# Chunk-end decay on the keys by ScalarE, two running states without scaled copies, and the key transpose behind the projections

## The chip, the cores and the metric

One core of one Trainium2 chip. The metric is the device time of one launch in microseconds (us), the median of several runs; one further execution was profiled. PE is TensorE, DVE VectorE, ACT ScalarE, POOL GpSimd, SP SyncE.

## What is computed

The input x has 4 sequences of 1024 tokens, 256 wide: 4096 tokens, 32 tiles of 128. After a layer norm, two branches are added to x: a gated linear attention block with its own MLP, and a mixture of 8 experts of which each token takes 2. The change lies in the attention, which works in chunks of 64 tokens with 4 heads (32 key columns and 64 value columns each):

```python
b = jnp.cumsum(g, axis=3)                       # log decay inside a chunk
qe = q * jnp.exp(b) * scale
A = jnp.einsum('bhncd,bhnsd->bhncs', qe, k * jnp.exp(-b))
A = jnp.where(mask, A, 0.0)
o_intra = jnp.einsum('bhncs,bhnsd->bhncd', A, v)
def step(S, xs):
    qe_c, k_c, v_c, b_c = xs
    blast = b_c[:, :, -1, :]
    o_inter = jnp.einsum('bhcd,bhde->bhce', qe_c, S)
    kd = k_c * jnp.exp(blast[:, :, None, :] - b_c)
    S_new = S * jnp.exp(blast)[..., None] + jnp.einsum('bhcd,bhce->bhde', kd, v_c)
    return (S_new, o_inter)
```

Behind it come a norm per head, a gate, the output projection Wo, a residual, a norm, and the MLP. The experts take the layer-normed input.

## The kernel before

The program has two phases. Until about 317 us the attention runs over the 32 tiles; the experts and the MLP, which follow, start while the last tiles run. The change touches the first phase alone.

Each engine has its own instruction stream, written out by hand, with a `body(h, q, i)` that is called for i = 0, 1, 2, ...; engines meet only through counting semaphores. In one body five tiles are at work: the tile i (norm), i-1 (transpose of the normed rows), a = i-2 (projections), b = i-3 (attention), c = i-4 (gate and Wo), d = i-5 (norm of the result). Bodies 0 to 7 stand alone, with the preparation of weights between them, bodies 8 to 31 run in a loop that holds 8 bodies, and the last ones are mixed with the steps of the second phase. An engine executes its stream strictly in the order in which it is written.

The order of one body, by engine, with the names used below:

- PE: KT, the transpose of ke of tile b into PSUM bank 4 (L1365); the projections of tile a, 128 columns wide, for the gate, q, k and the router (lines 1373 to 1379, recorded at L1342 to L1344); A, the scores ke by qbd of tile b (L1388); M, the keys ken by the values, one product per chunk and head (L1394); t1, the transpose of xr (L1401); vg, the projections to values and gate, 512 columns wide (L1409, recorded at L1342 to L1344); t2, the transpose of og of tile c (L1415); o, the two products for the output (L1424 with the states sts, L1428 with the masked scores `at`); Wo (L1437).
- ACT: ken, the copy of KT's result to SBUF (L747); sq of x2 with its sum (L750); au, e1, le, the log-sigmoid of the gate (L757 to L762); xn, xh; v_sb, the values (L776); oh, called ogT_h in the profile, the copy of t2's result (L780); eg, gs1 (L784, L787; gs1 appears as gs); eb and enb, the exponentials of the decays (L791, L793); sq of the output (L797), n_sb, sig.
- DVE: ss, xr (L982), rh, x2 (L992, x in the profile), nmr, gs, bn_stats, og1; sts of chunk 0 (L1017); s2e; `at`, the masked scores (L1028); the first state step (L1033); mu, ve; sts of chunk 1 (L1047); scores; the second state step (L1055); gl; fac (L1061); bs, the running sum (L1065); the low part of oh (L1068); xl; qe (L1086); ke (L1089).
- POOL: rhp, r2, og (L554), b_sb, sd, xs, qbd (L576; qe spread over the heads).

ke is the key times exp(-b). The state `tst` therefore is kept in a scale in which the decay at a chunk's end is put on later: `fac` carries the factor from one tile's last chunk to the next, `sts` holds for each chunk the state times its factor, and `o` reads `sts`:

```python
v.tensor_scalar(sts[:, 0, :], tst[:], fac[:], None, ALU.mult)
v.scalar_tensor_tensor(tst[:], tst[:], fac[:], bank[4][:, 0:dv], ALU.mult, ALU.add)
v.tensor_scalar(sts[:, 1, :], tst[:], eb[:, bp, CH - 1:CH], None, ALU.mult)
v.scalar_tensor_tensor(tst[:], tst[:], eb[:, bp, CH - 1:CH], bank[3][:, NH * CH:NH * CH + dv], ALU.mult, ALU.add)
v.tensor_tensor(fac[:], eb[:, bp, P - 1:P], keep[:, bass.ds(b.i + 1, 1)], ALU.mult)
```

## Time and profile before

| | |
|---|---|
| median of 3 runs | 911.25 us (908.29 to 913.69) |
| the profiled execution | 908.54 us, span 906.8 us |
| mean granted TensorE clock | 0.976 |
| one tile in the loop | 22 of 25 intervals between two ken are 6.6 to 7.2 us, most of them 6.85; three are 9.4 to 9.7 |
| the first phase | to about 317 us |

A row of the timeline gives the start and the duration of an instruction in us, the engine, the line, the operation, the tiles it writes and reads, and in brackets how long the engine was idle before it and what released it, where that was more than a little. Matmul rows with the same line and shape are merged, and their ends are modelled.

### The profile page before, as it was taken

How to read it: one execution, taken by the hardware profiler on the slowest of the kernel's cores; microseconds unless marked ns; L12 is line 12 of the kernel's file. 1: busy time of each engine (PE TensorE's matmuls, PEld its weight loads, DVE VectorE, ACT ScalarE, POOL GpSimd, SP SyncE). 2: the span in 40 equal slices, each digit the busy share in tenths (PEclk: the TensorE clock that was granted, in tenths of full speed). 3: DMA queues.
4: the chain of work that ended last, by engine and by line, in shares of the span. 5: the costliest groups of instructions: out<-in, count | busy, mean ns of one | idle time of the engine just before them, and what ended most of it. 6: DMA issues, size and time to landing. Idle time of an engine off the chain costs nothing.

```text
span 906.8 us, 27156 instructions
## 1 busy us (share of the span) xinstructions
PE 831.4 (92%) x8679; PEld 701.2 (77%) x8680; DVE 627.8 (69%) x1577; ACT 536.6 (59%) x1190; POOL 517.4 (57%) x660
## 2 busy tenths in 40 slices
PE   2788999989978698999998999999999999999995
PEld 1456766767647586999997888888888888888995
DVE  4899989989886799999996444444444444445783
ACT  2567878878755464666666555455555555555663
POOL 3356767867641148787716355555555555554663
PEclk9899999999997899999999999999999999999998
DMA  6042222224310416555432222222222222222310
GB/s 190 30 134 73 83 79 76 70 70 131 118 42 25 146 25 159 146 146 135 132 54 59 44 48 45 46 44 43 45 46 46 46 46 46 46 46 37 49 33 4
DMA packets 55040, 65.38 MB, mean 72 GB/s; under 512 B 9632, under 2 KB 50112, under 8 KB 54960
## 3 DMA queue, kind: packets, MB, share of 16 engines
q0 software_dynamic: 20064, 22.05, 15.2%
q1 hardware_dynamic: 34192, 41.54, 14.3%
q8 instruction: 42, 0.69, 0.3%
q10 hardware_dynamic: 704, 0.79, 0.3%
q14 instruction: 38, 0.31, 0.1%
HBM read 38.91 MB, written 26.35 MB: 72 GB/s over the span
## 4 chain that ended last, share of the span: by engine, by line
PE 60%; issue 15%; POOL 12%; DVE 8%; ACT 2%; DMA 1%; POOLq 0%; SPq 0%; DVEq 0%; ACTq 0%
PE bank L1342 18%; PE bank L1343 18%; PE bank L1344 18%; POOL rhp L544 3%; PE bank L1500 3%; POOL qbd L576 2%; POOL og L554 2%; POOL xs L571 2%; DVE hid L1266 1%; PE bank L1557 1%; PE bank L1556 1%; POOL b_sb L560 1%; DVE pm L919 1%; DVE hT_l L1244 1%; DMA fnw_sb<-in_fnw 1%
## 5 line engine op out<-in xcount | busy, mean ns | idle before, releaser
L1342 PE MATMUL bank<-xT_h,wall 128*128 128x256 f16 x1034 | 283.5, 274 | 10.2 <-DVE hid L1266 10.2
L1344 PE MATMUL bank<-xT_h,wall 128*128 128x256 f16 x1034 | 283.6, 274 | 0.0
L1343 PE MATMUL bank<-xT_l,wall 128*128 128x256 f16 x1034 | 283.5, 274 | 0.0
L1266 DVE SCALAR_TENSOR_TENSOR hid<-bank,usc,sg 128x512 f32<-128x512 f32 (+1 forms) x120 | 82.9, 691 | 131.4 <-PE bank L1344 93.2
L1342 PE MATMUL bank<-wall,hT_h 128*128 (+1 forms) x515 | 141.0, 274 | 0.5 <-DVE hT_h L1248 0.5
L1343 PE MATMUL bank<-wall,hT_h 128*128 (+1 forms) x515 | 140.9, 274 | 0.0
L1344 PE MATMUL bank<-wall,hT_l 128*128 (+1 forms) x515 | 140.8, 273 | 0.0
L681 POOL DMA_INDIRECT out_x<-yo,ids x71 | 113.4, 1597 | 32.6 <-issue 30.9
L1342 PEld LDWEIGHTS bank<-xT_h,wall 128*128 (+1 forms) x1034 | 101.8, 98 | 22.6 <-DVE hid L1266 11.1
L835 ACT ACTIVATE hT_h<-hid 128x512 f16<-128x512 f32 (+1 forms) x168 | 99.4, 592 | 28.0 <-DVE hid L1266 26.7
L1343 PEld LDWEIGHTS bank<-xT_l,wall 128*128 (+1 forms) x1034 | 101.8, 98 | 12.3
L1344 PEld LDWEIGHTS bank<-xT_h,wall 128*128 (+1 forms) x1034 | 101.7, 98 | 12.3
L872 ACT ACTIVATE sg<-bank,usc 128x512 f32<-128x512 f32 (+1 forms) x80 | 51.2, 640 | 79.5 <-PE bank L1344 76.0
L1255 DVE SCALAR_TENSOR_TENSOR xT_l<-bank,xT_h 128x512 f16<-128x512 f32 (+1 forms) x56 | 36.3, 649 | 80.1 <-ACT xT_h L858 79.5
L649 POOL DMA_INDIRECT xg<-rows,idg x71 | 78.0, 1098 | 23.5 <-issue 22.6
L692 POOL DMA_INDIRECT meta<-pairs,slot_i x64 | 72.3, 1129 | 19.5 <-issue 19.5
L646 POOL COPY usc<-ext 128x2 f32 x40 | 16.7, 419 | 114.2 <-DVE hid L1266 113.5
L1244 DVE TENSOR_TENSOR hT_l<-hid,hT_h 128x512 f16<-128x512 f32 (+1 forms) x112 | 71.5, 638 | 0.0
L852 ACT ACTIVATE yo<-bank,ysc 128x256 f32<-128x256 f32 x71 | 30.3, 471 | 64.0 <-PE bank L1557 64.0
L544 POOL TENSOR_TENSOR rhp<-rh,half 128x4 f32<-128x4 f32 x32 | 32.5, 1016 | 48.5 <-DVE rh L986 48.4
L1342 PEld LDWEIGHTS bank<-wall,hT_h 128*128 128x128 f16 x515 | 50.7, 98 | 6.8 <-issue 0.7
L1344 PEld LDWEIGHTS bank<-wall,hT_l 128*128 128x128 f16 x515 | 50.6, 98 | 6.0
(267 smaller groups left out, 2149.2 us busy)
## 6 DMA issues: line engine op xcount, KB each, us to landing
stage_u<-in_wup SPq DMA_DIRECT2D x9, 1408.0 KB, 6.5
stage_d<-in_wdn SPq DMA_DIRECT2D x9, 512.0 KB
xin<-in_x SPq DMA_DIRECT2D x32, 128.0 KB, 2.1
rows<-xr SPq DMA_DIRECT2D x32, 128.0 KB, 1.9
rows<-n_sb SPq DMA_DIRECT2D x32, 128.0 KB, 1.7
out_x<-b_sb SPq DMA_DIRECT2D x32, 128.0 KB, 1.8
xg<-rows SPq DMA_DIRECT2D x16, 256.0 KB
out_x<-yo POOLq DMA_DIRECT2D x16, 256.0 KB, 4.5
```

The lines of the kernel that those rows point to most:

```text
L544: g.tensor_tensor(rhp[:], rh[:], half[:], ALU.pow).then_inc(sem("rhp_ready"), 1)
L649: g.indirect_dma_start(out=xg[:, x_.q, a, :], out_offset=None, in_=rows, in_offset=bass.IndirectOffsetOnAxis(ap=idg[:, x_.q, a:a + 1], axi ...
L681: g.indirect_dma_start(out=out, out_offset=bass.IndirectOffsetOnAxis(ap=ids[:, w.q, a:a + 1], axis=0), in_=yo[:, w.q, a, :], in_offset=Non ...
L692: g.indirect_dma_start(out=meta, out_offset=bass.IndirectOffsetOnAxis(ap=slot_i[:, m_, k:k + 1], axis=0), in_=pairs[:, m_, k, :], in_offse ...
L835: s.activation(hT_h[:, m_.q, 2 * n:2 * n + 2, 0:w], hid[:, g_, 0:2 * w].rearrange("p (c n) -> p c n", c=2), ACT.Copy).then_inc(sem("hth_re ...
L872: s.activation(sg[:, g_, 0:2 * w], gb[:, 0:2 * w], ACT.Silu, scale=gs_).then_inc(sem("sg_ready"), 1)
L1244: v.tensor_tensor(hT_l[:, m_.q, 2 * n:2 * n + 2, 0:w], hid[:, g_, 0:2 * w].rearrange("p (c n) -> p c n", c=2), hT_h[:, m_.q, 2 * n:2 * n + ...
L1255: v.scalar_tensor_tensor(xT_l[:, q, :, 0:w], bank[0][:, 0:2 * w].rearrange("p (k n) -> p k n", k=KD), XS, xT_h[:, q, :, 0:w], ALU.mult, AL ...
L1266: v.scalar_tensor_tensor(hid[:, g_, 0:2 * w], vb[:, 0:2 * w], vs, sg[:, g_, 0:2 * w], ALU.mult, ALU.mult).then_inc(sem("h_ready"), 1)
L1342: m.matmul(outp, hi, whi, start=first, stop=False, skip_group_check=True)
L1343: m.matmul(outp, hi, wlo, start=False, stop=False, skip_group_check=True)
L1344: return m.matmul(outp, lo, whi, start=False, stop=last, skip_group_check=True)
```

## The change

The decay of a chunk's end goes onto the keys: two new ACT copies write `kd`, the 64 tokens of each chunk of ke times eb of the chunk's last token (for the second chunk times fac, which also clears the state at the end of a sequence). KT transposes kd instead of ke, so the states come out in the scale in which `o` reads them: s0 for a tile's first chunk, in two buffers, s1 for its second. sts and tst go, and with them two DVE instructions; the two state steps stay, one at each old place. fac gets two columns and moves from the end of tile b's steps to the place between eb and qe of tile a. On PE, KT moves from ahead of the projections to behind them; on ACT, ken moves from the head of the body to behind au, and the two copies of kd take its old place. The semaphore of the state steps counts 2 per tile instead of 5.

```diff
--- before.py
+++ after.py
@@ -224,9 +224,10 @@
         gs = over("gs", [P, 2, DV])
         at = over("at", [P, NH, CH])
         ken = over("ken", [P, 2, P])
-        tst = over("tst", [P, dv])
-        fac = over("fac", [P, 1])
-        sts = over("sts", [P, 2, dv])
+        fac = over("fac", [P, 2])
+        s0 = over("s0", [P, 2, dv])
+        s1 = over("s1", [P, dv])
+        kd = over("kd", [P, P])
         sq = over("sq", [P, DV])
         ss = over("ss", [P, NH])
         rh = over("rh", [P, NH])
@@ -493,7 +494,7 @@
             g.memset(smask[:], 1.0).then_inc(sem("cst"), 1)
             g.memset(hmask[:], 0.0).then_inc(sem("cst"), 1)
             g.memset(keep[:], 1.0).then_inc(sem("cst"), 1)
-            g.memset(tst[:], 0.0).then_inc(sem("cst"), 1)
+            g.memset(s0[:], 0.0).then_inc(sem("cst"), 1)
             g.memset(fac[:], 0.0).then_inc(sem("cst"), 1)
             g.memset(zm[:], 1.0).then_inc(sem("cst"), 1)
             g.memset(half[:], -0.5).then_inc(sem("cst"), 1)
@@ -742,9 +743,11 @@
                 lp, ap, bp, cp, dp = l.q % 2, a.q % 2, b.q % 2, c.q % 2, d.q % 2
                 if B:
 
-                    act.wait_ge(sem("kt_done"), b.i + 1)
-                    wait(act, sem("m_done"), b.i - 1)
-                    s.activation(ken[:, bp, :], bank[4][:, P:2 * P], ACT.Copy).then_inc(sem("ken_ready"), 1)
+                    act.wait_ge(sem("ke_ready"), b.i + 1)
+                    act.wait_ge(sem("fac_ready"), b.i + 1)
+                    wait(act, sem("kt_done"), b.i)
+                    s.activation(kd[:, 0:CH], ke[:, bp, 0:CH], ACT.Copy, scale=eb[:, bp, CH - 1:CH]).then_inc(sem("kd_ready"), 1)
+                    s.activation(kd[:, CH:P], ke[:, bp, CH:P], ACT.Copy, scale=fac[:, bp:bp + 1]).then_inc(sem("kd_ready"), 1)
                 if 0 <= i - 5 < NT and part in (None, 0):
                     act.wait_ge(sem("x2_ready"), d.i + 1)
                     s.activation(sq2[:], x2[:, dp, :], ACT.Square, accum_out=s2[:, dp:dp + 1]).then_inc(sem("s2_ready"), 1)
@@ -755,6 +758,12 @@
                         act.wait_ge(sem("sc_cols"), 3)
                         act.wait_ge(sem("weights_late"), 16 * 5)
                     s.activation(au[:], bank[1][:, 0:P], ACT.Abs, bias=bgk[:], scale=ew3[:, 0:1]).then_inc(sem("au_ready"), 1)
+                if B:
+
+                    act.wait_ge(sem("kt_done"), b.i + 1)
+                    wait(act, sem("m_done"), b.i - 1)
+                    s.activation(ken[:, bp, :], bank[4][:, P:2 * P], ACT.Copy).then_inc(sem("ken_ready"), 1)
+                if A:
                     act.wait_ge(sem("au_ready"), a.i + 1)
                     s.activation(e1[:], au[:], ACT.Exp, scale=-1.0).then_inc(sem("e1_ready"), 1)
                     act.wait_ge(sem("e1_ready"), a.i + 1)
@@ -787,7 +796,7 @@
                     s.activation(gs1[:], eg[:], ACT.Ln, bias=ones[:, 0:1]).then_inc(sem("lg_ready"), 1)
                 if A:
                     act.wait_ge(sem("bs_ready"), a.i + 1)
-                    wait(act, sem("st_steps"), 5 * (a.i - 1))
+                    wait(act, sem("st_steps"), 2 * (a.i - 1))
                     s.activation(eb[:, ap, :], bs[:], ACT.Exp, scale=GSCALE).then_inc(sem("eb_ready"), 1)
                     wait(act, sem("ke_ready"), a.i)
                     s.activation(enb[:], bs[:], ACT.Exp, scale=-GSCALE).then_inc(sem("enb_ready"), 1)
@@ -1009,12 +1018,6 @@
                     wait(dve, sem("og_ready"), c.i)
                     v.tensor_tensor(og1[:].rearrange("p (h e) -> p h e", h=NH), bank[5][:, 0:DV].rearrange("p (h e) -> p h e", h=NH),
                                     rep(rhp[:], 2, dv), ALU.mult).then_inc(sem("og1_ready"), 1)
-                if B:
-
-                    n = sem("st_steps")
-                    wait(dve, sem("o_done"), b.i)
-                    wait(dve, n, 5 * b.i)
-                    v.tensor_scalar(sts[:, 0, :], tst[:], fac[:], None, ALU.mult).then_inc(n, 1)
                 if 0 <= i - 5 < NT and part in (None, i - NT - 3):
                     dve.wait_ge(sem("s2_ready"), d.i + 1)
                     wait(dve, sem("r2_ready"), d.i - 1)
@@ -1029,8 +1032,9 @@
                 if S:
                     v.bn_aggr(mv[:, q % 2, :], st[:]).then_inc(k, 1)
                 if B:
-                    dve.wait_ge(n, 5 * b.i + 1)
-                    v.scalar_tensor_tensor(tst[:], tst[:], fac[:], bank[4][:, 0:dv], ALU.mult, ALU.add).then_inc(n, 1)
+                    n = sem("st_steps")
+                    wait(dve, n, 2 * b.i)
+                    v.scalar_tensor_tensor(s1[:], s0[:, bp, :], eb[:, bp, CH - 1:CH], bank[4][:, 0:dv], ALU.mult, ALU.add).then_inc(n, 1)
                 if A:
 
                     dve.wait_ge(sem("qk_done"), a.i + 1)
@@ -1042,23 +1046,19 @@
                     dve.wait_ge(k, 2 * t.i + 2)
                     wait(dve, sem("sd_ready"), t.i)
                     v.tensor_scalar(ve[:, 0:1], mv[:, q % 2, 1:2], 1e-5, None, ALU.add).then_inc(sem("ve_ready"), 1)
-                if B:
-                    dve.wait_ge(n, 5 * b.i + 2)
-                    v.tensor_scalar(sts[:, 1, :], tst[:], eb[:, bp, CH - 1:CH], None, ALU.mult).then_inc(n, 1)
                 if S:
                     v.tensor_scalar(ve[:, 1:2], mv[:, q % 2, 1:2], 1.0 + 1e-6, 1e-11, ALU.mult, ALU.add).then_inc(sem("ve_ready"), 1)
                 if A:
                     v.tensor_scalar(scores[:, bass.ds(a.i, 1), :].rearrange("p o e -> p (o e)"), bank[1][:, 3 * P:3 * P + E], ew3[:, 2:3], None, ALU.mult).then_inc(sem("sc_ready"), 1)
                 if B:
 
-                    dve.wait_ge(n, 5 * b.i + 3)
-                    v.scalar_tensor_tensor(tst[:], tst[:], eb[:, bp, CH - 1:CH], bank[3][:, NH * CH:NH * CH + dv], ALU.mult, ALU.add).then_inc(n, 1)
+                    dve.wait_ge(n, 2 * b.i + 1)
+                    dve.wait_ge(sem("fac_ready"), b.i + 1)
+                    v.scalar_tensor_tensor(s0[:, 1 - bp, :], s1[:], fac[:, bp:bp + 1], bank[3][:, NH * CH:NH * CH + dv], ALU.mult, ALU.add).then_inc(n, 1)
                 if A:
                     dve.wait_ge(sem("le_ready"), a.i + 1)
                     dve.wait_ge(sem("mu_ready"), a.i + 1)
                     v.scalar_tensor_tensor(gl[:], mu[:], ew3[:, 0:1], le[:], ALU.mult, ALU.subtract).then_inc(sem("gl_ready"), 1)
-                if B:
-                    v.tensor_tensor(fac[:], eb[:, bp, P - 1:P], keep[:, bass.ds(b.i + 1, 1)], ALU.mult).then_inc(n, 1)
                 if A:
                     dve.wait_ge(sem("gl_ready"), a.i + 1)
                     wait(dve, sem("enb_ready"), a.i)
@@ -1083,6 +1083,8 @@
 
                     dve.wait_ge(sem("eb_ready"), a.i + 1)
                     wait(dve, sem("qbd_ready"), a.i - 1)
+                    wait(dve, sem("kd_ready"), 2 * (a.i - 1))
+                    v.tensor_tensor(fac[:, ap:ap + 1], eb[:, ap, P - 1:P], keep[:, bass.ds(a.i + 1, 1)], ALU.mult).then_inc(sem("fac_ready"), 1)
                     v.scalar_tensor_tensor(qe[:, ap, :], bank[1][:, P:2 * P], qsc[:], eb[:, ap, :], ALU.mult, ALU.mult).then_inc(sem("qe_ready"), 1)
                     dve.wait_ge(sem("enb_ready"), a.i + 1)
                     wait(dve, sem("kt_done"), a.i - 1)
@@ -1358,11 +1360,6 @@
                 a, b, c = l.back(1), l.back(2), l.back(3)
                 A, B, C = 0 <= i - 2 < NT, 0 <= i - 3 < NT, 0 <= i - 4 < NT
                 ap, bp, cp = a.q % 2, b.q % 2, c.q % 2
-                if B:
-
-                    pe.wait_ge(sem("ke_ready"), b.i + 1)
-                    wait(pe, sem("st_steps"), 5 * b.i)
-                    m.transpose(bank[4][:, P:2 * P], ke[:, bp, :], ident[:]).then_inc(sem("kt_done"), 1)
                 if A:
 
                     pe.wait_ge(sem("xl_ready"), a.i + 1)
@@ -1379,6 +1376,10 @@
                     ins.then_inc(sem("qk_done"), 1)
                 if B:
 
+                    pe.wait_ge(sem("kd_ready"), 2 * b.i + 2)
+                    wait(pe, sem("st_steps"), 2 * b.i)
+                    m.transpose(bank[4][:, P:2 * P], kd[:], ident[:]).then_inc(sem("kt_done"), 1)
+                    pe.wait_ge(sem("ke_ready"), b.i + 1)
                     pe.wait_ge(sem("qbd_ready"), b.i + 1)
                     wait(pe, sem("at_ready"), b.i)
                     pe.wait_ge(sem("ken_ready"), b.i + 1)
@@ -1415,13 +1416,13 @@
                         ins = m.transpose(bank[6][:, k * P:(k + 1) * P], og[:, cp, k * P:(k + 1) * P], ident[:])
                     ins.then_inc(sem("t2_done"), 1)
                 if B:
-                    pe.wait_ge(sem("st_steps"), 5 * b.i + 3)
+                    pe.wait_ge(sem("st_steps"), 2 * b.i + 1)
                     pe.wait_ge(sem("at_ready"), b.i + 1)
                     wait(pe, sem("og1_ready"), b.i)
                     for c_ in range(2):
                         t_ = slice(c_ * CH, (c_ + 1) * CH)
                         for n in range(NH):
-                            m.matmul(bank[5][t_, n * dv:(n + 1) * dv], qbd[:, bp, n, t_], sts[:, c_, :], start=n == 0, stop=False, skip_group_check=True)
+                            m.matmul(bank[5][t_, n * dv:(n + 1) * dv], qbd[:, bp, n, t_], (s0[:, bp, :], s1[:])[c_], start=n == 0, stop=False, skip_group_check=True)
                     for n in range(NH):
                         for c_ in range(2):
                             t_ = slice(c_ * CH, (c_ + 1) * CH)
@@ -1481,7 +1482,7 @@
                     pe.wait_ge(sem("ke_ready"), NT)
                     pe.wait_ge(sem("gs_ready"), NT)
                     pe.wait_ge(sem("at_ready"), NT)
-                    pe.wait_ge(sem("st_steps"), 5 * NT)
+                    pe.wait_ge(sem("st_steps"), 2 * NT)
                     pe.wait_ge(sem("up_lo"), 2)
                 ru = rd = 0
                 if DU <= i - 1 < S0:
```

## Rows read from the trace of the kernel before

**Rows 1.** Busy time by engine, one stretch of the loop; columns as in the first line.

```profile
core 0: us, PE busy (x) PEld busy (x) DVE busy (x) ACT busy (x) POOL busy (x), PEclk, DMA share, GB/s
140.00:195.00 55.00, 52.49 (x726) 37.67 (x726) 51.14 (x199) 43.50 (x132) 40.85 (x53) 1.00 0.24 77
```

**Rows 2.** Timeline of ACT over one tile of the loop.

```profile
156.40 0.42 ACT L750 ACTIVATE sq<-x 128x256 f32<-128x256 f32 x1 [0.68 <-DVE x L992]
...
156.82 0.44 ACT L757 ACTIVATE au<-bank,bgk,ew 128x128 f32<-128x128 f32 x1
...
159.10 0.47 ACT L776 ACTIVATE v_sb<-bank,ew 128x256 f32<-128x256 f32 x1 [0.31 <-PE bank L1344]
159.67 0.38 ACT L780 ACTIVATE ogT_h<-bank 128x256 fp32r<-128x256 f32 x1
159.95 0.47 ACT L784 ACTIVATE eg<-bank,neg 128x256 f32<-128x256 f32 x1
...
160.87 0.29 ACT L791 ACTIVATE eb<-bs 128x128 f32<-128x128 f32 x1
...
163.66 0.44 ACT L757 ACTIVATE au<-bank,bgk,ew 128x128 f32<-128x128 f32 x1
```

**Rows 3.** Timeline of PE over the same tile.

```profile
155.09 0.32 PE L1365 MATMUL bank<-ident,ke 128*128 128x128 f32 x1
...
156.47 0.65 PE L1388 MATMUL bank<-qbd,ke 128*64 128x256 f32 x4
...
158.47 0.38 PE L1343 MATMUL bank<-w1l,xh 128*128 128x512 f16 x1
158.69 0.38 PE L1344 MATMUL bank<-w1h,xl 128*128 128x512 f16 x1
159.19 0.44 PE L1415 MATMUL bank<-ident,og 128*128 128x128 f32 x2
```

**Rows 4.** Timeline of POOL, the same tile.

```profile
158.41 0.72 POOL L554 TENSOR_TENSOR og<-og,gs 128x256 f32<-128x256 f32 x1
...
161.62 1.04 POOL L576 TENSOR_TENSOR qbd<-qe,hmask 128x512 f32<-128x512 f32 x1 [0.38 <-DVE qe L1086]
```

**Rows 5.** Timeline of DVE, the same tile.

```profile
159.90 0.15 DVE L1061 TENSOR_TENSOR fac<-eb,keep 128x1 f32<-128x1 f32 x1
...
161.19 0.35 DVE L1086 SCALAR_TENSOR_TENSOR qe<-bank,qsc,eb 128x128 f32<-128x128 f32 x1
161.46 0.34 DVE L1089 SCALAR_TENSOR_TENSOR ke<-bank,ew,enb 128x128 f32<-128x128 f32 x1
...
162.04 0.77 DVE L982 TENSOR_SCALAR xr<-xin,mv,sd 128x256 f32<-128x256 f32 x1
...
162.80 0.41 DVE L992 TENSOR_TENSOR x<-bank,xn 128x256 f32<-128x256 f32 x1
```

**Rows 6.** Timeline of ACT, two early tiles, first and last ken of the stretch.

```profile
46.92 0.47 ACT L776 ACTIVATE v_sb<-bank,ew 128x256 f32<-128x256 f32 x1 [2.05 <-PE bank L1344]
...
50.91 0.26 ACT L747 ACTIVATE ken<-bank 128x128 f32<-128x128 f32 x1
...
76.97 0.28 ACT L747 ACTIVATE ken<-bank 128x128 f32<-128x128 f32 x1
...
256.82 0.28 ACT L747 ACTIVATE ken<-bank 128x128 f32<-128x128 f32 x1
```

**Rows 7.** Timeline of PE, the A of two early tiles.

```profile
42.31 1.12 PE L1388 MATMUL bank<-qbd,ke 128*64 128x256 f32 x4 [0.76 <-ACT ken L747]
...
51.43 0.65 PE L1388 MATMUL bank<-qbd,ke 128*64 128x256 f32 x4 [0.49 <-ACT ken L747]
```

**Rows 8.** The tile sts: engine, line, count, then duration in ns, least, median, most.

```profile
L1017 DVE TENSOR_SCALAR sts<-tst,fac x32: 238/246/248, 31.4 to 274.2; 128x64 f32<-128x64 f32 x32
L1047 DVE TENSOR_SCALAR sts<-tst,eb x32: 246/546/820, 33.1 to 275.1; 128x64 f32<-128x64 f32 x32
```

**Rows 9.** Busy time by engine and granted clock, two short stretches.

```profile
40.00:45.00 5.00, 4.24 (x44) 2.74 (x42) 3.14 (x15) 4.00 (x8) 1.75 (x2) 0.50 0.08 26
...
190.00:195.00 5.00, 3.37 (x47) 1.85 (x44) 3.06 (x13) 1.73 (x6) 1.38 (x3) 1.00 0.32 107
```

## Prediction

> **What bounds the kernel now.** I read the busy table by stages first. In the stretch from 140 to 195 us, the loop over the 128-token tiles, PE is busy 52.49 of 55 us and DVE 51.14 [rows 1]: two engines near full, so neither share says which one sets the period, and I followed one tile in the timeline, engine by engine. The period is 6.84 us, from one au to the next, 156.82 to 163.66 [rows 2].
>
> On PE [rows 3] the reader is to see one small hole. The matmuls of vg (the 128x512 ones) start 0.22 us apart, the last at 158.69, so the transposes of og (t2, L1415) could start at 158.91. They start at 159.19, just after POOL's og ends (158.41 + 0.72 = 159.13) [rows 3, 4]. So PE has 0.28 us to spare per tile: its own work is 6.84 - 0.28 = 6.56 us.
>
> On ACT [rows 2] the reader is to see a run without holes from ogT_h (159.67, the copy of t2's result) through eg and gs1 to eb (160.87), and one hole of 0.68 us ahead of sq (L750), which waits for DVE's x. On DVE [rows 5], qe starts when eb ends (161.16), at 161.19, then ke, then xr, which takes 0.77 us and ends at 162.81, just after POOL's qbd (161.62 + 1.04 = 162.66) [rows 4]; x comes behind it at 162.80. As qbd itself waits for qe, xr always meets qbd. So today's loop is: t2, ogT_h, eg, gs1, eb, qe, qbd, xr, then DVE and POOL up to og, and t2 again. The piece of it that matters below is ogT_h to the next au: 163.66 - 159.67 = 3.99 us, by qe, qbd, xr, x and sq. Today au leads to nothing on PE that is urgent: ken, which the matmuls A and M (L1388, L1394) wait for, was copied ahead of sq, and its transpose KT (L1365) stood ahead of the projections, so the whole round trip PE to ACT to PE lay under the 1.38 us from KT (155.09) to A (156.47) [rows 3].
>
> **The change part by part.**
>
> *KT behind the projections, ken behind au.* This is the edit with a price. A now waits for a ken that can't start before KT, which can't start before the projections end; and on ACT, ken stands behind au, which stands behind sq, which waits for x. That closes a new loop, A to A:
> - A to ogT_h: 159.67 - 156.47 = 3.20 us [rows 2, 3], less what t2 no longer waits for og. That is 0.28 at most; ogT_h also stands behind v_sb (159.10, 0.47 us), so I take 0.20: 3.00.
> - ogT_h to au: 3.99 as today.
> - fac put between eb and qe: 0.15 [rows 5], from 0 (if xl still held qe) to 0.15; I take 0.15, as qe starts when eb ends.
> - au to ken: au takes 0.44, and an ACT instruction that needs nothing of the one ahead starts 0.10 before that one's end (ogT_h to 160.05, eg at 159.95) [rows 2]: 0.34.
> - ken itself 0.28, and 0.26 from its end to A. Few A of the trace wait for ken; one such ken runs from 50.91 to 51.17 and its A starts at 51.43 [rows 6, 7]. I take 0.26, from 0.05 (t2 behind og, 159.13 to 159.19) up.
>
> The sum is 3.00 + 3.99 + 0.15 + 0.34 + 0.28 + 0.26 = 8.02 us against 6.84, which is 1.18 us per tile. The period holds over 25 intervals, from the ken at 76.97 to that at 256.82, three of them longer than the rest, by the ends of the unrolled loop and a late DMA [rows 6]; the loop runs through those too. So 25 x 1.18 = 29.5 us.
>
> What is queued behind A on PE: M, t1, vg, t2 and the rest of the tile, in order. What DVE does behind m_done (at, the state steps, gl, the scan) moves with A; relative to A it is no later than today, where fac, one ahead of the scan, starts 3.43 us after A [rows 3, 5]. eb comes 4.20 us after A in the new loop (3.00 and 160.87 - 159.67), so the scan is in time. og has slack too, since PE comes later.
>
> The floor of this edit is PE's own loop, if sq and au were early: PE then stands from KT's start for 0.32 (KT) to about 0.47 (au first, 0.34, begun some 0.13 after KT's start, my estimate), then ken 0.28 and 0.26: 0.86 to 1.01 us. Half of KT's 0.32 is already in the 6.56, since the next matmul starts under it. So 6.56 + 0.70 to 0.85 is 7.26 to 7.41, or 0.42 to 0.57 per tile.
>
> *kd on ACT (two scaled copies of 128x64).* No row has this shape; nearest are ken 128x128 at 0.28 and au, with two column operands, at 0.44: 0.56 to 0.88 for both. They can start when ke ends, 161.80, and sq can't start before x ends, 163.21 [rows 5]: 1.41 us of cover, out of which ken has gone. I take nothing. If that cover went, sq and with it the loop would come later by up to 0.88 per tile. KT's wait for kd: kd is ready by about 162.7, and KT's new place is the end of the projections, 156.47 + 6.84 = 163.31; nothing there.
>
> *sts gone.* DVE loses two instructions per tile, 0.25 and 0.55 us in the median [rows 8]. Neither lies on the new loop, whose DVE pieces are qe, xr, rh and x. I take nothing; the other bound is the gain of rival 1. The two state steps keep shape and count, PE's reads of s0 and s1 are as wide as those of sts, and a wider memset at the start is hidden by the loads: nothing.
> The Trainium skill says in Perfetto Trace Analysis, section Optimizing Scalar/DVE Operations, that when DVE is saturated it may pay to move work to Scalar. DVE at 51.14 of 55 us looks saturated; by that rule the sum would be a gain of 0.80 x 25 = 20 us (an estimate from that page and the medians of sts), by the rows a loss, as the work that goes is not what PE waits for.
>
> *Outside the steady stretch.* Four tiles ahead of it are stretched by weight preparation; there the new wait costs between 0 and 1.18 each, and I take half: 2.4 us. The phase behind 317 us doesn't change.
>
> The sum: 29.5 + 2.4 = 31.9 us. The profiled execution took 908.54 us (its span 906.8), the median of the runs is 911.25 (908.29 to 913.69). 908.5 + 31.9 = 940.4; I say 940.
>
> **The rivals.**
>
> *1. Faster: DVE was the bound.* If DVE sets the period and ken is in time, up to 0.80 us per tile goes: 908.5 - 20 = 888, more likely near 895, as the start-to-start gain is smaller than the durations. For it: 93% busy, and sts waiting for the port. It decides if PE stands no more than its spare 0.28 us per tile for ken; against it, KT alone takes 0.32 and ken 0.28 behind it.
>
> *2. The short loop.* au and ken come early because xr no longer meets qbd or x is early for another reason; then only PE's own loop counts: 25 x 0.42 to 0.57 = 10.5 to 14 us, 919 to 923, up to 925 with the tiles ahead. For it: it is the least that the edit can cost. Against it: qbd and xr both follow qe in fixed order.
>
> *3. TensorE's clock.* Each tile would hold a gap on PE of about 8.02 - 6.56 = 1.5 us, and at the two loop ends the wait for ken falls together with DVE's hole. Early, where PE stands for long, the granted clock was 0.50, half of 2.4 GHz (40 to 45 us), and A to v_sb took 46.92 - 42.31 = 4.61 us instead of 2.63 [rows 2, 3, 6, 7, 9]: 2 us more per tile in that state. In every tile that is 50 us more, 990. At the three long intervals alone it is 6 us, 946. Against it in every tile: at 190 to 195 us PE was busy 3.37 of 5 us and the clock was 1.00 [rows 9]; the new tiles have 6.56 of 8.02.
> The Trainium skill says the same of the cause in TensorE: Matmul & The Clock Gate, section Part 1: The HAM clock gate: throttled is the default, and activity releases it; by that rule this rival is open at the loop ends.
>
> *4. No change.* The gains of DVE outside the steady stretch and in the tail cancel a loss smaller than rival 2's: within 4.5 us of before. No row speaks for it.
>
> **How the numbers follow.** The loop of 8.02 us has 0.62, with its own range of 930 (fac and the tiles ahead at nothing, ken to A half as long: 25 x 0.90 = 22) to 952 (cost ahead in full, 4.7, the clock at the long intervals, 6, and some more wait at A); rival 2 has 0.20; rival 3 in every tile 0.05; rival 1 0.06; rival 4 0.07. About 0.5% is what a measurement here can tell from no change. Faster 0.06, same 0.07, slower 0.87. The range of 918 to 954 holds the loop and rival 2 and leaves out 0.18.
>
> **What would show it.** Right: the ken to ken period near 8.0 us; on PE a hole of 1 to 1.5 us ahead of L1388's successor, released by ken; au starting where sq ends, and ken right behind it; xr still at about 0.77; t2 not waiting for og; `at` on DVE waiting for M. Wrong: a period below 6.84, or PE without that hole; a period near 7.4 with au waiting for the projections rather than for sq (rival 2); a granted clock well below 1.00 over the whole stretch (rival 3); kd ending after the projections, so that PE waits at KT.

## The result and the profile after

The changed kernel takes 952.5 us (median of 4 runs, 952.01 to 954.61), the kernel before 910.88 on the same chip: a ratio of 1.0483 [1.0447, 1.0519]. Against the 911.25 us shown above that is 955.3, just past the upper end of the range. The direction was right, the size was not. The profiled execution took 952.37 us, its span grew from 906.8 to 950.7, by 43.9 us, and the mean granted clock fell from 0.976 to 0.961.

**Where the time came in.** DVE writes x once per body, so the starts of x in the two traces show how far the changed kernel has fallen behind by then. First the timeline of the kernel before, x of bodies 5, 6, 7, 8, 33 and 36:

```profile
52.40 0.41 DVE L992 TENSOR_TENSOR x<-bank,xn 128x256 f32<-128x256 f32 x1
61.40 0.42 DVE L992 TENSOR_TENSOR x<-bank,xn 128x256 f32<-128x256 f32 x1
70.63 0.42 DVE L992 TENSOR_TENSOR x<-bank,xn 128x256 f32<-128x256 f32 x1
77.48 0.41 DVE L992 TENSOR_TENSOR x<-bank,xn 128x256 f32<-128x256 f32 x1
...
260.37 0.42 DVE L992 TENSOR_TENSOR x<-bank,xn 128x256 f32<-128x256 f32 x1
...
311.64 0.43 DVE L992 TENSOR_TENSOR x<-bank,xn 128x256 f32<-128x256 f32 x1 [1.07 <-PE bank L1344]
```

The same bodies in the timeline of the kernel after:

```profile
54.41 0.41 DVE L1001 TENSOR_TENSOR x<-bank,xn 128x256 f32<-128x256 f32 x1
65.87 0.41 DVE L1001 TENSOR_TENSOR x<-bank,xn 128x256 f32<-128x256 f32 x1
78.59 0.42 DVE L1001 TENSOR_TENSOR x<-bank,xn 128x256 f32<-128x256 f32 x1
88.07 0.41 DVE L1001 TENSOR_TENSOR x<-bank,xn 128x256 f32<-128x256 f32 x1
...
301.11 0.42 DVE L1001 TENSOR_TENSOR x<-bank,xn 128x256 f32<-128x256 f32 x1
...
353.64 0.43 DVE L1001 TENSOR_TENSOR x<-bank,xn 128x256 f32<-128x256 f32 x1 [1.09 <-PE bank L1346]
```

By body 5 it is 2.01 us late, by body 6 4.47, by body 7 7.96, by body 8 10.59, by body 33 40.74, by body 36 42.00. So the 25 intervals of the loop cost 40.74 - 10.59 = 30.15 us, where the forecast had 29.5; the few tiles ahead of the loop cost 10.6, where it had 2.4; and 43.9 - 40.7 = 3.2 us come behind body 33, where it had nothing.

**One tile of the loop.** The timeline of the kernel after, by engine, 165 to 175 us (ACT answers to [rows 2], PE to [rows 3], DVE to [rows 5]).

```profile
165.92 0.44 ACT L760 ACTIVATE au<-bank,bgk,ew 128x128 f32<-128x128 f32 x1
166.26 0.26 ACT L765 ACTIVATE ken<-bank 128x128 f32<-128x128 f32 x1
...
169.77 0.38 ACT L789 ACTIVATE ogT_h<-bank 128x256 fp32r<-128x256 f32 x1
...
172.57 0.34 ACT L750 ACTIVATE kd<-ke,fac 128x64 f32<-128x64 f32 x1
...
173.93 0.44 ACT L760 ACTIVATE au<-bank,bgk,ew 128x128 f32<-128x128 f32 x1
174.27 0.27 ACT L765 ACTIVATE ken<-bank 128x128 f32<-128x128 f32 x1
...
166.77 0.65 PE L1389 MATMUL bank<-qbd,ke 128*64 128x256 f32 x4 [1.07 <-ACT ken L765]
...
169.20 0.38 PE L1416 MATMUL bank<-ident,og 128*128 128x128 f32 x2
...
173.32 0.31 PE L1381 MATMUL bank<-ident,kd 128*128 128x128 f32 x1
174.78 0.65 PE L1389 MATMUL bank<-qbd,ke 128*64 128x256 f32 x4 [1.15 <-ACT ken L765]
...
171.38 0.16 DVE L1087 TENSOR_TENSOR fac<-eb,keep 128x1 f32<-128x1 f32 x1 [0.45 <-ACT eb L800]
171.46 0.34 DVE L1088 SCALAR_TENSOR_TENSOR qe<-bank,qsc,eb 128x128 f32<-128x128 f32 x1
...
172.31 0.77 DVE L991 TENSOR_SCALAR xr<-xin,mv,sd 128x256 f32<-128x256 f32 x1
```

The loop is the one that the forecast drew: au, ken 0.34 behind it, A 0.51 behind that, ogT_h 3.00 behind A, and au again 4.16 behind ogT_h; ken to ken is 8.01 us. PE stands for 1.07 to 1.15 us ahead of A, released by ken. The view of waits, 90 to 300 us, says the same in sum (total us, times, longest):

```profile
PE bank L1389 <- ACT ken L765: 33.7, 25, 3.5
```

**The tiles ahead of the loop.** PE's KT, A and vg behind x of body 6, and A behind x of body 7, timeline of the kernel after:

```profile
64.14 0.31 PE L1381 MATMUL bank<-ident,kd 128*128 128x128 f32 x1
...
67.75 1.12 PE L1389 MATMUL bank<-qbd,ke 128*64 128x256 f32 x4 [3.30 <-ACT ken L765]
...
69.68 0.63 PE L1344 MATMUL bank<-w1h,xh 128*128 128x512 f16 x1
70.11 0.63 PE L1345 MATMUL bank<-w1l,xh 128*128 128x512 f16 x1
...
80.32 1.12 PE L1389 MATMUL bank<-qbd,ke 128*64 128x256 f32 x4 [3.42 <-ACT ken L765]
```

and what ACT and DVE do just before:

```profile
66.32 0.42 ACT L753 ACTIVATE sq<-x 128x256 f32<-128x256 f32 x1 [2.49 <-DVE x L1001]
...
67.08 0.27 ACT L765 ACTIVATE ken<-bank 128x128 f32<-128x128 f32 x1
...
62.81 2.42 DVE L967 SCALAR_TENSOR_TENSOR wall<-stage_u,fu,wall 128x1408 f16<-128x1408 f32 x1
```

DVE scales a piece of the weights for 2.42 us ahead of x. sq waits for x, and ken, whose transpose KT was done at 64.45, stands behind sq on ACT. So PE stands for 3.3 us, and then A takes 1.12 us instead of 0.65, and vg's matmuls start 0.43 apart instead of 0.22. The windows show the granted clock (us, then busy time of PE, PEld, DVE, ACT, POOL, then PEclk):

```profile
65.00:70.00 5.00, 2.25 (x23) 1.11 (x24) 3.13 (x13) 2.19 (x8) 2.95 (x4) 0.67 0.98 326
70.00:75.00 5.00, 5.00 (x43) 3.10 (x42) 2.83 (x13) 2.67 (x8) 1.55 (x3) 0.65 0.55 177
...
155.00:160.00 5.00, 3.41 (x26) 1.56 (x27) 3.18 (x16) 2.50 (x8) 3.34 (x5) 0.54 0.08 26
170.00:175.00 5.00, 3.67 (x61) 3.18 (x58) 4.12 (x14) 4.33 (x16) 2.71 (x4) 1.00 0.21 70
```

The third row lies at an end of the unrolled loop (bodies 16 and 17): there the two intervals between x are 10.36 and 10.20 us against 9.55 and 6.86 before, 4.15 more for the two; at the next end (24, 25) 10.30 and 10.20 against 9.40 and 6.86, 4.24 more. Two ordinary intervals would give 2.3.

### The profile page after: what moved, and what is told of

Read it like the earlier page. It is cut to its first block, busy times and chain, and to the rows that moved or that the text cites. A ratio compares the mean times of both kernels' runs of the same rounds, so it can differ in the third digit from the quotient of the medians.

```text
span 950.7 us, 27166 instructions
## 1 busy us (share of the span) xinstructions
PE 840.7 (88%) x8679; PEld 705.8 (74%) x8680; DVE 610.4 (64%) x1513; ACT 547.6 (58%) x1254; POOL 518.9 (55%) x660
## 4 chain that ended last, share of the span: by engine, by line
PE 65%; issue 14%; DVE 10%; ACT 6%; POOL 3%; DMA 1%; DVEq 1%; SPq 0%; POOLq 0%; ACTq 0%
PE bank L1344 19%; PE bank L1346 18%; PE bank L1345 18%; PE bank L1501 2%; PE bank L1389 2%; PE bank L1402 1%; DVE hid L1268 1%; PE bank L1558 1%; PE bank L1557 1%; ACT eg L793 1%; ACT au L760 1%; DVE x L1001 1%; PE bank L1395 1%; ACT ogT_h L789 1%; ACT eb L800 1%
## 5 line engine op out<-in xcount | busy, mean ns | idle before, releaser
L1344 PE MATMUL bank<-xT_h,wall 128*128 128x256 f16 x1034 | 283.6, 274 | 10.6 <-DVE hid L1268 10.6
L682 POOL DMA_INDIRECT out_x<-yo,ids x71 | 113.1, 1593 | 32.2 <-issue 30.4
L1257 DVE SCALAR_TENSOR_TENSOR xT_l<-bank,xT_h 128x512 f16<-128x512 f32 (+1 forms) x56 | 36.3, 649 | 80.5 <-ACT xT_h L867 79.8
L1389 PE MATMUL bank<-qbd,ke 128*64 128x256 f32 x128 | 24.8, 464 | 49.7 <-ACT ken L765 49.7
L577 POOL TENSOR_TENSOR qbd<-qe,hmask 128x512 f32<-128x512 f32 x32 | 33.3, 1041 | 58.2 <-DVE qe L1088 58.2
```

Of the source, the lines that this page charges most:

```text
L682: g.indirect_dma_start(out=out, out_offset=bass.IndirectOffsetOnAxis(ap=ids[:, w.q, a:a + 1], axis=0), in_=yo[:, w.q, a, :], in_offset=Non ...
L1257: v.scalar_tensor_tensor(xT_l[:, q, :, 0:w], bank[0][:, 0:2 * w].rearrange("p (k n) -> p k n", k=KD), XS, xT_h[:, q, :, 0:w], ALU.mult, AL ...
L1344: m.matmul(outp, hi, whi, start=first, stop=False, skip_group_check=True)
L1389: ins = m.matmul(bank[3][t_, 0:NH * CH], ke[:, bp, t_], qbd[:, bp, :, t_], start=True, stop=True)
```

## The experiments

Theory: the loss is the loop A, ogT_h, qe, xr, x, sq, au, ken, A, and in the early tiles and at the loop ends the same wait lasts long enough to cost TensorE's clock too. Rivals: the kd copies or PE's wait for kd; DVE's weight work alone, without the clock; PE's own floor. "Late by" below is the start of x against the kernel before, at bodies 5, 8 and 36; after has 2.0, 10.6, 42.0. "Period" is the interval between two x in ordinary tiles of the loop, 8.01 in after and 6.85 before. In the edits `...` stands for lines left out, among them the old place of a line that moved.

**1. order_alone: the kernel before with only the two new places.**

```diff
 # ACT: ken from the head of the body to behind au
+                if B:
+                    act.wait_ge(sem("kt_done"), b.i + 1)
...
+                    s.activation(ken[:, bp, :], bank[4][:, P:2 * P], ACT.Copy).then_inc(sem("ken_ready"), 1)
 # PE: KT, still of ke, from ahead of the projections to ahead of A
...
+                    m.transpose(bank[4][:, P:2 * P], ke[:, bp, :], ident[:]).then_inc(sem("kt_done"), 1)
```

> The kernel before with only the order changed: KT behind the projections and ken behind au; sts, tst and fac stay as they were, no kd. Theory (the new loop from A to A through sq, au and ken is the whole loss): the loop keeps all terms but fac ahead of qe (0.08 as measured in the changed kernel), so 7.9 to 8.0 us per tile and nearly all of the 43 us: 946 to 952. Rival (the new operations, kd with its waits and the state steps, carry a good part): clearly less loss, below 940.

Measured: 945.56 us against 909.18, 1.0403 [1.0365, 1.0442]; period 7.84 to 7.85; late by -1.1, 7.9, 36.3. It is just under the 946 that was expected. The order alone gives 1.0403 where the whole change gives 1.0483. The 0.16 us between 7.85 and 8.01 is the size of fac's row between eb and qe; that piece was not run by itself.

**2. rest_alone: the changed kernel with KT and ken at their old places.**

```diff
 # PE, ahead of the projections again
+                    pe.wait_ge(sem("kd_ready"), 2 * b.i + 2)
...
+                    m.transpose(bank[4][:, P:2 * P], kd[:], ident[:]).then_inc(sem("kt_done"), 1)
 # ACT, directly behind the two kd
...
+                    s.activation(ken[:, bp, :], bank[4][:, P:2 * P], ACT.Copy).then_inc(sem("ken_ready"), 1)
```

> The changed kernel with KT back ahead of the projections and ken at the head of the body behind kd: the decay on the keys and the states kept apart, without the new order. Theory: PE now stands at KT for kd, which ACT writes some 0.9 us after ke, and the loop KT, A, ogT_h, eb, ke, kd is 7.4 to 7.6 us: 924 to 934, less loss than the order alone (945.6). Rival (these operations are free, DVE even gains 0.6 us per tile): at or below the kernel before, 893 to 910.

Measured: 926.65 us against 908.29, 1.0208 [1.019, 1.0225]; period 7.49 to 7.67; late by 2.7, 3.9, 15.9. The waits of this run, 85 to 250 us:

```profile
PE bank L1364 <- ACT kd L750: 19.9, 21, 1.0
```

KT at its old place waits about 1 us per tile for kd. The kd copies have a price of their own as soon as KT keeps its early place, and DVE's two instructions fewer do not make up for it: rival 1 is out from this side too.

**3. ken_ahead_of_sq: the changed kernel with ken directly behind kd, ahead of sq and au.**

```diff
                     s.activation(kd[:, CH:P], ke[:, bp, CH:P], ACT.Copy, scale=fac[:, bp:bp + 1]).then_inc(sem("kd_ready"), 1)
+                    act.wait_ge(sem("kt_done"), b.i + 1)
...
+                    s.activation(ken[:, bp, :], bank[4][:, P:2 * P], ACT.Copy).then_inc(sem("ken_ready"), 1)
```

> The changed kernel with ken moved ahead of sq and au on ACT; KT stays behind the projections. Theory: ken no longer waits for x, so what is left is PE's own loop with the round trip or A, ogT_h, eb, ke, projections, KT, ken, A: 7.3 to 7.45 us per tile instead of 8.01, 14 to 17 us less there, and 5 to 9 us less ahead of the steady stretch, where ken no longer waits behind DVE's weight work: 926 to 934. Rival (the round trip from KT to ken to A alone makes the 8.0, the place behind au does not matter): within 3 us of 952.

Measured: 921.53 us, 1.0134 [1.0097, 1.0171]; period 7.42; late by 2.0, 1.9, 10.7. One instruction's place on ACT is worth 31 us. It went below the 926 that was expected at the least. The loss by body 8 fell by 8.7 us, inside the 5 to 9 expected, but the loop ends, now 10.02 + 6.85 and 9.70 + 6.85, gave back 7.6 us where four ordinary tiles would give 2.4.

The 7.42 us lie next to rival 2's 7.26 to 7.41, but PE stands in two places. The timeline of this run, DVE, PE:

```profile
176.78 0.34 DVE L1088 SCALAR_TENSOR_TENSOR ke<-bank,ew,enb 128x128 f32<-128x128 f32 x1
177.22 0.22 PE L1341 MATMUL bank<-xh,w1h 128*128 128x128 f16 x1 [0.17 <-issue]
...
178.38 0.31 PE L1378 MATMUL bank<-ident,kd 128*128 128x128 f32 x1
179.25 0.65 PE L1386 MATMUL bank<-qbd,ke 128*64 128x256 f32 x4 [0.56 <-ACT ken L753]
```

One place is A, which waits for ken. The other is the start of the projections: by the code they wait for the ke of the tile before, and they start 0.10 us behind its end at 177.12. So the loop goes from A by ogT_h, eb, fac, qe, ke and the projections to KT, ken and A, as the expectation's second form has it, and not through PE alone.

**4. ken_early_first8: that place in bodies 0 to 7 alone.**

```diff
+                if B and i < 2 * U:
...
+                    s.activation(ken[:, bp, :], bank[4][:, P:2 * P], ACT.Copy).then_inc(sem("ken_ready"), 1)
...
-                if B:
+                if B and i >= 2 * U:
```

> The changed kernel with ken ahead of sq in the first eight bodies only (those with weight preparation between them). Theory: the loss of 8 us beyond the forecast ahead of the steady stretch comes from ken standing behind x, which stands behind DVE's weight work, and from the half clock that follows PE's hole of over 3 us: 5 to 9 us less than the changed kernel, 943 to 948, and the steady period stays at 8.01. Rival (it comes from kd, which ACT writes only behind its own weight copies, so that KT is late): less than 2 us gained.

Measured: 942.86 us, 1.0379 [1.0339, 1.0419]; period 8.01; late by 2.1, 2.1, 32.2. So 10.6 - 2.1 = 8.5 us of the early loss come from ken behind sq; the other 2 are there by body 5 already.

**5. warm_holes: the changed kernel, with PE's wait for ken filled by matmuls of 192 columns into columns of bank 3 that nobody reads; 20 in body 5, 33 in bodies 6 and 7, and 33 in the first of the 8 bodies of the unrolled loop.**

```diff
                     m.transpose(bank[4][:, P:2 * P], kd[:], ident[:]).then_inc(sem("kt_done"), 1)
+                    warm = {5: 20, 6: 33, 7: 33, 8: 33}.get(i, 0)
...
+                    for _ in range(warm):
+                        m.matmul(bank[3][:, 320:512], w1h[:, 0, 0:P], w1h[:, 0, 0:192], start=True, stop=True)
```

> The changed kernel with extra matmuls (192 columns, result never read) that fill PE's long holes ahead of A: 20 in body 5, 33 each in bodies 6, 7 and in the first body of the unrolled loop. They add work only in the hole, so by themselves they cost nothing where the hole is over 3 us, and up to 2 us once at the loop's entry. Theory (clock): the granted clock stays at 1.00 behind the holes, vg takes 0.21 per matmul instead of 0.43, 1.5 to 2 us less for each of three early tiles and about 1.8 at each of two loop ends: 943 to 948. Rival (the clock is not what costs there, only the series of work is): 951 to 956.

Measured: 943.6 us, 1.0382 [1.034, 1.0424]; late by 2.2, 5.4, 33.9. The timeline of this run behind x of body 6:

```profile
62.96 2.89 PE L1386 MATMUL bank<-w1h 128*128 128x192 f16 x33
66.27 0.65 PE L1394 MATMUL bank<-qbd,ke 128*64 128x256 f32 x4 [0.42 <-ACT ken L765]
67.40 0.38 PE L1344 MATMUL bank<-w1h,xh 128*128 128x512 f16 x1
67.61 0.38 PE L1345 MATMUL bank<-w1l,xh 128*128 128x512 f16 x1
```

and its windows:

```profile
65.00:70.00 5.00, 4.58 (x59) 2.99 (x58) 3.62 (x16) 3.60 (x11) 4.14 (x6) 1.00 1.01 382
...
150.00:155.00 5.00, 4.17 (x52) 2.96 (x50) 3.48 (x16) 2.50 (x8) 2.94 (x4) 1.00 0.17 54
```

ken is waited for all the same, but the granted clock is 1.00 where it was 0.67, A takes 0.65 again, and vg's matmuls start 0.21 apart. Work that computes nothing makes the kernel 9 us faster. By body 8 the clock is worth 10.6 - 5.4 = 5.2 us of the 8.5; the other 3.3 remain with the clock full, the wait for DVE's weight work put in series with PE. The loop ends fell to 10.36 + 8.03 and 10.28 + 8.03, about 2.2 us each: the clock's again. The fill cost 1.5 us itself where the loop is entered (body 9 at 9.49).

**6. kt_inside: number 3 with KT between the second and the third of the projection groups.**

```diff
                             three(bank[1][:, w], w1h[:, k, w], w1l[:, k, w], xh[:, ap, k, :], xl[:, ap, k, :], k == 0, k == KD - 1)
+                        if B and f == 1:
+                            pe.wait_ge(sem("kd_ready"), 2 * b.i + 2)
...
+                            m.transpose(bank[4][:, P:2 * P], kd[:], ident[:]).then_inc(sem("kt_done"), 1)
```

> The kernel with ken ahead of sq, and KT put between the second and the third group of the projections, so that the rest of them covers part of the round trip to ACT. Theory: the loop loses about 0.35 us of its 7.42: 7.0 to 7.1 us per tile, 911 to 915. Rival (the round trip is not what is left, something else holds 7.42): within 2 us of 921.5.

Measured: 914.51 us, 1.0074 [1.0056, 1.0092]; period about 7.08; late by 1.3, 1.2, 4.9. With other matmuls over the round trip, A no longer waits for ken, and 0.34 of the 0.57 us per tile that number 3 still lost goes, about half of its lost time.

**7. kd_early: number 6 with the two kd at the end of ACT's previous body, and fac behind ke.**

```diff
 # DVE
...
-                    v.tensor_tensor(fac[:, ap:ap + 1], eb[:, ap, P - 1:P], keep[:, bass.ds(a.i + 1, 1)], ALU.mult).then_inc(sem("fac_ready"), 1)
                     v.scalar_tensor_tensor(qe[:, ap, :], bank[1][:, P:2 * P], qsc[:], eb[:, ap, :], ALU.mult, ALU.mult).then_inc(sem("qe_ready"), 1)
                     v.scalar_tensor_tensor(ke[:, ap, :], bank[1][:, 2 * P:3 * P], ew3[:, 1:2], enb[:], ALU.mult, ALU.mult).then_inc(sem("ke_ready"), 1)
...
+                    v.tensor_tensor(fac[:, ap:ap + 1], eb[:, ap, P - 1:P], keep[:, bass.ds(a.i + 1, 1)], ALU.mult).then_inc(sem("fac_ready"), 1)
 # ACT: the two kd, of tile a, from the head of the body to ahead of sig
```

> As kt_inside, with the two copies of kd ahead of sig at the end of ACT's previous body and fac behind ke. Theory: fac leaves the loop (0.16 as the order alone showed) and kd is ready before KT's place: 6.8 to 6.95 us per tile, at or a little below the kernel before, 904 to 911. Rival (kd and fac were not on the loop any more): as kt_inside.

Measured: 927.22 us, 1.0218 [1.0201, 1.0235]; period 7.62. A miss in the wrong direction. The timeline of this run, DVE, POOL, PE:

```profile
171.99 0.34 DVE L1087 SCALAR_TENSOR_TENSOR ke<-bank,ew,enb 128x128 f32<-128x128 f32 x1
172.25 0.96 DVE L1089 TENSOR_TENSOR fac<-eb,keep 128x1 f32<-128x1 f32 x1
172.15 1.04 POOL L577 TENSOR_TENSOR qbd<-qe,hmask 128x512 f32<-128x512 f32 x1 [0.80 <-DVE qe L1084]
173.93 0.33 PE L1375 MATMUL bank<-ident,kd 128*128 128x128 f32 x1 [0.67 <-ACT kd L809]
```

fac, one element wide, takes 0.96 us: it starts just behind POOL's qbd and ends with it (173.21 and 173.19). kd waits for fac, and KT for kd.

**8. eb_ahead_of_eg: number 7 with eb and enb ahead of eg and gs1 on ACT.**

```diff
 # ACT
...
+                    s.activation(eb[:, ap, :], bs[:], ACT.Exp, scale=GSCALE).then_inc(sem("eb_ready"), 1)
...
+                    s.activation(enb[:], bs[:], ACT.Exp, scale=-GSCALE).then_inc(sem("enb_ready"), 1)
...
                     s.activation(eg[:], bank[2][:, DV:2 * DV], ACT.Exp, scale=neg[:]).then_inc(sem("eg_ready"), 1)
...
                     s.activation(gs1[:], eg[:], ACT.Ln, bias=ones[:, 0:1]).then_inc(sem("lg_ready"), 1)
```

> As kd_early, with eb and enb ahead of eg and gs1 on ACT. Theory: all loops that have shown up run through ogT_h, eg, gs1, eb; eb is then held by the scan on DVE instead, and the loop falls to PE's own 6.56 us or a little above: 6.55 to 6.75 us per tile, 899 to 906. Rival (DVE's scan is no earlier than today's eb): as kd_early.

Measured: 914.67 us, 1.0083 [1.0062, 1.0103]; period 6.95 to 7.18; late by -1.3, -2.2, 1.7. Better than number 7, but short of what was expected: fac still takes 0.96.

**9. ken_wait_behind_A: the changed kernel, with PE's wait for ken moved behind A, which does not read it (an 8-column matmul takes the wait).**

```diff
-                    pe.wait_ge(sem("ken_ready"), b.i + 1)
-                    pe.wait_ge(sem("v_ready"), b.i + 1)
                     ...
                     ins.then_inc(sem("a_done"), 1)
+                    pe.wait_ge(sem("ken_ready"), b.i + 1)
+                    pe.wait_ge(sem("v_ready"), b.i + 1)
+                    m.matmul(bank[3][:, 504:512], w1h[:, 0, 0:P], w1h[:, 0, 0:8], start=True, stop=True)
```

> The changed kernel with PE's wait for ken (and for the values) moved from ahead of A to behind it, since only M reads ken; one tiny matmul of 8 columns whose result is never read stands between A and M. Theory: A's 0.58 us no longer stands in the loop: 8.01 - 0.58 and some hundredths, 7.4 to 7.5 us per tile, 14 us less there and about 2 us less ahead of the steady stretch: 934 to 940. Rival (M, not A, is what the later engines wait for and A is hidden already): within 3 us of 952.

Measured: 928.74 us against 909.79, 1.0205 [1.0174, 1.0235]; period 7.34; late by 0.9, 6.9, 20.4. Only M needs ken; that A stood behind the wait cost about 0.67 us per tile. It went below 934, the lower end of what was expected.

**10. fac_between: number 7 with fac between qe and ke, kd one place earlier on ACT (ahead of n_sb), and PE's wait as in number 9.**

```diff
 # DVE: fac directly behind qe
                     v.scalar_tensor_tensor(qe[:, ap, :], bank[1][:, P:2 * P], qsc[:], eb[:, ap, :], ALU.mult, ALU.mult).then_inc(sem("qe_ready"), 1)
...
+                    v.tensor_tensor(fac[:, ap:ap + 1], eb[:, ap, P - 1:P], keep[:, bass.ds(a.i + 1, 1)], ALU.mult).then_inc(sem("fac_ready"), 1)
```

> As kd_early, with fac between qe and ke instead of behind ke, kd ahead of n_sb, and PE's wait for ken behind A. In kd_early fac met POOL's qbd and took 0.96 us instead of 0.15. Theory: fac ends before qbd starts and takes 0.15 again, and the round trip is hidden under A: what is left is the loop by og, which has lost sts: 6.65 to 6.85 us per tile, 900 to 908. Rival (fac's place did not matter, something else made kd_early slow): above 915.

Measured: 908.27 us, 0.998 [0.9963, 0.9996]; period 6.75; late by -2.1, -2.2, -3.3. That is at the upper end of what was expected. Three edits part it from number 7; number 12 tries fac's place by itself.

**11. eb_first_fac_between: number 10 with the edit of number 8.** Its new line is that of number 8.

> As fac_between, with eb and enb ahead of eg and gs1. Theory: eb is held by the scan on DVE alone, PE's own 6.56 us is next: 6.55 to 6.75 us per tile, 897 to 905, faster than the kernel before. Rival (DVE or POOL hold it at the loop by og): as fac_between.

Measured: 904.27 us (900.41 to 908.18, 10 runs), 0.9943 [0.9921, 0.9965]; period mostly 6.87, and 6.57 once in eight bodies; late by -2.8, -3.8, -6.0. The time is the one expected, the period is not (6.55 to 6.75 expected): 3.8 of the 6.0 us are gained ahead of the loop, so the expectation's account of the loop was not borne out. It is the one version whose median lies more than 0.5% under the kernel before.

**12. kd_early_fac_between: number 7 with its one suspect put right, fac between qe and ke.** Its edit is that of number 10, and nothing else.

> kd_early with one edit: fac between qe and ke instead of behind ke. Theory (fac behind ke starts while POOL's qbd runs and is held to its end, 0.96 us, and kd, KT and A wait for it): fac takes 0.15 to 0.20 again and the tile falls from 7.62 to 6.85 to 7.0 us: 907 to 913. Rival (kd's place ahead of sig is what made kd_early slow): above 920.

Measured: 907.18 us (903.45 to 909.76, 10 runs) against 909.06, 0.9971 [0.9948, 0.9995]; period 6.80 to 6.81. The tile fac in number 7 (durations in ns, least, median, most):

```profile
L1089 DVE TENSOR_TENSOR fac<-eb,keep x32: 585/959/961, 28.4 to 283.4; 128x1 f32<-128x1 f32 x32
```

and in number 12:

```profile
L1086 DVE TENSOR_TENSOR fac<-eb,keep x32: 147/149/152, 27.5 to 262.3; 128x1 f32<-128x1 f32 x32
```

One place on DVE moved a one-element instruction from 0.96 to 0.15 us and the kernel from 927.22 to 907.18.

## Why the prediction missed

**The step that failed is "Outside the steady stretch": four tiles ahead, between 0 and 1.18 us each, half taken, 2.4 us.** By body 8 it was 10.6. The term took the steady tile's price as the most that an early tile can pay. But the price of ken behind sq is however late x is, and in an early tile x stands behind 2.42 us of weight work on DVE, so PE stood for 3.3 us instead of 1.1. Experiment 4 gives the ken part, 8.5 us; experiment 5 divides it into 5.2 for the clock, which fell behind such a hole, and 3.3 for the wait. The remaining 2 are there by body 5, and they come with the new operations, not with the order: order_alone, without kd, is 1.1 us ahead there, and rest_alone, with kd and without the new order, 2.7 late. The trace of after has KT waiting for kd twice in that stretch, the first time with ACT's scaling of a weight piece ahead of kd (ACT's and PE's timeline, two of the first tiles):

```profile
39.67 2.83 ACT L731 ACTIVATE wall<-stage_u,fu 128x1408 f16<-128x1408 f32 x2 [1.30 <-DVE fu L949]
42.40 0.33 ACT L749 ACTIVATE kd<-ke,eb 128x64 f32<-128x64 f32 x1
...
43.03 0.48 PE L1381 MATMUL bank<-ident,kd 128*128 128x128 f32 x1 [1.74 <-ACT kd L750]
...
53.63 0.33 PE L1381 MATMUL bank<-ident,kd 128*128 128x128 f32 x1 [0.67 <-ACT kd L750]
```

That the early 2 us are this wait, among the new operations, is read from the rows, not tried by itself. So kd's "nothing" held in the loop, where KT waited for nothing at 173.32, and not in the first tiles.

The base of the sum was low too: the 31.9 us were added to the profiled execution's 908.5 us instead of to the median, 911.25. That is 2.7 of the 14.9 us between 940.4 and 955.3.

Point by point, the rest:

- *The loop of 8.02 us per tile.* Measured 8.01, by the steps as written: ogT_h 3.00 behind A (3.00), ogT_h to au 4.16 (3.99 + 0.15), au to ken 0.34 (0.34), ken 0.26 (0.28), ken to A 0.25 (0.26). t2 at 169.20 no longer waits for og, and xr is still at 0.77 behind qbd. Experiments 1 and 3 show that it is the order, and in it ken's place on ACT.
- *25 x 1.18 = 29.5.* Measured 30.15, with a compensation in it: the two loop ends cost 8.4 us instead of 4 x 1.16 = 4.6, and the interval with the late DMA 0.8 less than before. Rival 3 at the loop ends was true to that extent, as experiment 5 shows (2.2 us each back at full clock); at every tile it was false, with 1.00 granted from 170 to 175 us.
- *The phase behind is unchanged.* 3.2 us came behind body 33: 1.3 by body 36 and 1.9 later. No experiment divides them. Experiment 1 shows nothing behind body 36 (its span grew by 36.3 us, as late as it was there), and the runs of the kernel before differ by more than 1.9 among themselves (908.29 to 913.69), so the later part may be scatter.
- *sts gone: nothing.* Experiment 2 has DVE's saving without the new order and loses 2.1%. The Trainium skill says that moving work to Scalar may make sense when DVE is saturated (Perfetto Trace Analysis, section Optimizing Scalar/DVE Operations). With DVE at 93% it did not pay here, and the measurement decides: the moved work put a round trip through kd in front of KT, 1.0 us per tile.
- *Rival 2, the short loop.* False for the change, since au and ken waited for sq. Its price was met by the kernel in which ken does not, 919 to 923 forecast and 921.53 measured (experiment 3), but in part by luck: the round trip alone would make about 6.56 + 0.87 - 0.16 = 7.27 us (an estimate from [rows 3, 4] and the rows of experiment 3, KT to A less half of KT), and the rest is PE's wait for ke.

## What to carry to other kernels

When an instruction is moved behind another one on an in-order engine, price it with the worst that the one ahead waits for, stage by stage, not with the steady tile: here the same place cost 1.2 us per tile in the loop and 3.3 us of standing PE ahead of it. A hole of several us on TensorE can be paid twice, once as the wait and once in the granted clock behind it: 3.3 and 5.2 us here by body 8. And put a semaphore's wait in front of the first instruction that reads the data, not of the group: that was worth 24 us here (experiment 9).
